# A fixed pattern for the first stage, and three units of the second WKV in its tail

## The chip, the cores and the metric

The kernel runs on one core of one Trainium2 chip. The core has TensorE (PE in the rows), VectorE (DVE), ScalarE (ACT), GpSimd (POOL) and SyncE (SP), each with a queue of its own that is worked through in order, and DMA engines. Engines wait for each other by semaphores. The metric is the time of the program on the device in microseconds. Three runs took 1117.11 to 1117.55 us, the median is 1117.34.

## The reference, cut to what matters

Two layers, each x = x + FFN(WKV(x, side, side)). Batch 4, 512 steps, 512 channels.

```python
def _bi_wkv(r, k, v, w, u, time_emb):        # k = v = the side input
    tf = sigmoid(sum(time_emb))
    decay = exp(-exp(w)) * (0.5 + 0.5 * tf)
    ek = exp(minimum(k, 30.0)); ekv = ek * v
    # forward and backward scans over time: a = a * decay + ekv, b = b * decay + ek
    euk = exp(minimum(u + k, 30.0))
    num = nf + nb - ekv + euk * v
    den = df + db - ek + euk
    return sigmoid(r) * (num / maximum(den, 1e-8)) * (0.8 + 0.2 * tf)
```

The first FFN is a mixture: softmax over 16 experts, the best two per token, each silu(t w1') * (t w3') times w2', and a shared expert of the same form with 704 inner channels. The second FFN quantises its two weight matrices to three values, clip(round(w / mean|w|), -1, 1), with a norm and a quantisation ahead of each product.

Only sigmoid(r) of the second WKV depends on the first layer. Its ratio num / den needs just the side input, so the kernel works it out long before it is used.

## The kernel before, in words

A unit is one batch and one chunk of 128 channels: 16 units of 128 x 512 a layer, unit u = 4 b + c.

*Prologue.* Decay and factors. It is a block of instructions of its own, and the next block begins when all engines have ended it.

*First stage.* For each unit, SP loads k and x; VectorE clips (`prep_dve`), ACT takes exponentials (`prep_act`), POOL multiplies (`prep_pool`), VectorE makes four scans, four combining operations and `mixed` (`mix_dve`). TensorE turns `mixed` and multiplies it by the gate (`turn`), ACT casts it to a high part (`x_hi`) and copies the turned tokens, POOL makes the low part (`x_lo`). The shared expert goes by batches: six up tiles of 24 matmuls each (`up`), each followed by tanh on ACT (`tanh`), two operations on VectorE (`hidden`), a cast on ACT (`h_hi`) and a subtraction on POOL (`h_lo`); then four down tiles of 18 matmuls (`down`) with evictions (`evict`) from one bank of PSUM. The order is written out: `tiles_of(b, c)` gives up tiles 2c and 2c + 1 of batch b - 1 to unit (b, c) for c below 3, and all four downs of batch b - 1 follow unit (b, 3). TensorE thus does the downs directly ahead of the up tiles of the next batch. In the tail, after the last unit, VectorE chooses the experts (`choose`) and places the rows (`place_rows`), POOL scatters the tokens to the expert slots, and TensorE does the last batch.

*Expert stage.* 47 blocks of 128 rows, three blocks to a unit of the second WKV. Each block has an `up`, a `down`, and high and low parts of its rows on ACT and VectorE. When the expert changes, SP loads the next weights, ACT and POOL split them (lines 909, 915, 868, 872). VectorE also carries, spread over the three blocks of a unit (`part` 0, 1, 2, in `early` and `late`), the unit and one piece of the quantised weights: scaled and clipped below in part 1 (line 1026), clipped above and rounded in part 2 (line 1029); ACT waits for the rounding ahead of its tanh in part 2 and finishes the piece there (`ternary`).

*Last stage.* The second FFN, tile by tile. The change does not touch it.

## Time and profile before

| | before |
|---|---|
| median of three runs | 1117.34 us |
| profiled execution | 1117.92 us |
| its span, first to last instruction | 1116.2 us |
| VectorE busy | 914.1 us, 82% |
| TensorE matmul busy | 797.3 us, 71% |
| ACT busy | 523.1 us |
| POOL busy | 445.3 us |
| mean granted TensorE clock | 0.893 of full speed |

The busy shares are means over stages with different limits. The first stage ends near 373 us, the expert stage near 821, and what follows is the last stage. A term of a sum is therefore read in its own stretch: who waits there, for whom, and how far apart two like instructions stand. Line numbers in the rows are those of the kernel printed above.

### The profile page before, as it was taken

The page shows a single profiled execution, that of the slowest core. Times are in us where ns is not written, and L with a number is a line of the kernel's source. Part 1 is how long each engine was busy: PE and PEld are TensorE (multiplying, and loading weights), DVE is VectorE, ACT ScalarE, POOL GpSimd, SP SyncE. Part 2 cuts the span into 40 slices and gives each one's busy share as a digit, 9 for nine tenths or more (in the row PEclk, how much of TensorE's full clock was granted, in tenths as well). Part 3 has the DMA queues.
Part 4 walks back from the last instruction along what each step waited for, and adds up shares of the span by engine and source line. Part 5 has one row for each costly group of instructions (what it writes and reads, how often), then busy time and mean ns, then how long its engine had stood idle before and what let it go on. Part 6 is the DMA issues. An engine that isn't in the chain of part 4 may idle for free. (4 is left out here: it accounts for less than half of the span.)

```text
span 1116.2 us, 15668 instructions
## 1 busy us (share of the span) xinstructions
PE 797.3 (71%) x3931; PEld 608.9 (55%) x3949; DVE 914.1 (82%) x979; ACT 523.1 (47%) x858; POOL 445.3 (40%) x352
## 2 busy tenths in 40 slices
PE   1018759778999569968967967988823677777764
PEld 1017538557676459857856856878712333333332
DVE  7999994996851199988979988999916999999885
ACT  3335443313211344454344434553304888888874
POOL 3863313403347561447065065452044444552210
PEclk9999879889999779988978988999956788898998
DMA  3326652320034754565454553663156344441111
GB/s 119 99 80 226 246 207 86 132 75 10 20 123 163 267 162 140 167 213 158 156 164 141 199 166 122 223 204 115 40 200 178 75 98 102 104 93 40 38 38 38
DMA packets 66218, 145.82 MB, mean 131 GB/s; under 512 B 7731, under 2 KB 7731, under 8 KB 65907
## 3 DMA queue, kind: packets, MB, share of 16 engines
q1 hardware_dynamic: 56438, 120.02, 32.2%
q0 software_dynamic: 9728, 25.17, 8.9%
q8 instruction: 24, 0.39, 0.1%
q14 instruction: 28, 0.23, 0.1%
HBM read 103.75 MB, written 41.42 MB: 130 GB/s over the span
## 5 line engine op out<-in xcount | busy, mean ns | idle before, releaser
L868 POOL TENSOR_TENSOR wul<-rawu,wuh 128x704 f32 (+1 forms) x64 | 111.9, 1778 | 168.8 <-ACT wuh L909 168.8
L1102 PE MATMUL ps<-wuh,ah 128*128 x376 | 135.5, 360 | 41.6 <-POOL wul L868 37.0
L1102 PE MATMUL ps<-wul,ah 128*128 x376 | 128.6, 342 | 0.0
L1102 PE MATMUL ps<-wuh,al 128*128 x376 | 128.4, 341 | 0.0
L1432 PE MATMUL ps_i<-wq,xqT 128*128 128x512 bf16 x254 | 80.3, 487 | 36.3 <-DVE pre L1379 34.8
L1102 PEld LDWEIGHTS ps<-wuh,ah 128*128 128x128 f32 x376 | 77.1, 205 | 50.7 <-issue 50.5
L934 ACT ACTIVATE gatev<-ps 128x352 f32<-128x352 f32 x47 | 21.8, 464 | 158.7 <-DVE piece L1029 87.5
L872 POOL TENSOR_TENSOR wdl<-rawd,wdh 128x512 f32 (+3 forms) x48 | 66.6, 1414 | 44.9 <-ACT wdh L915 44.9
L662 PE MATMUL ps_u<-xh,s13h 128*128 128x512 f32 (+1 forms) x192 | 79.3, 413 | 0.0
L662 PE MATMUL ps_u<-xl,s13h 128*128 128x512 f32 (+1 forms) x192 | 77.8, 405 | 0.0
L1102 PEld LDWEIGHTS ps<-wul,ah 128*128 128x128 f32 x376 | 77.8, 207 | 0.0
L662 PE MATMUL ps_u<-xh,s13l 128*128 128x512 f32 (+1 forms) x192 | 77.6, 404 | 0.0
L1102 PEld LDWEIGHTS ps<-wuh,al 128*128 128x128 f32 x376 | 77.2, 205 | 0.0
L642 PE MATMUL ps_t<-ident,mixed 128*128 128x128 f32 x64 | 13.5, 347 | 87.3 <-DVE mixed L266 87.3
L1432 PEld LDWEIGHTS ps_i<-wq,xqT 128*128 128x128 bf16 x256 | 29.6, 120 | 82.1 <-issue 67.6
L392 POOL TENSOR_TENSOR hl<-hf,hh 128x512 fp32r<-128x512 f32 (+1 forms) x24 | 32.7, 1365 | 96.9 <-ACT hh L467 96.8
L1475 PE MATMUL ps_z<-wq,hqT 128*128 128x512 bf16 x241 | 56.3, 386 | 16.2 <-ACT hqT L1269 16.1
L1115 PE MATMUL ps_o<-wdh,bh 128*128 x141 | 63.2, 448 | 5.1 <-DVE bl L978 4.7
L675 PE MATMUL ps_y<-s2h,hh 128*128 128x512 f32 x96 | 43.8, 457 | 25.3 <-ACT y_sb L473 24.7
L518 DVE SCALAR_TENSOR_TENSOR th<-th,ps_u 128x512 f32<-128x512 f32 (+1 forms) x24 | 16.4, 682 | 54.7 <-ACT th L460 54.7
L642 PEld LDWEIGHTS ps_t<-ident,mixed 128*128 128x128 f32 x64 | 9.1, 174 | 91.4 <-DVE mixed L266 69.4
L1115 PE MATMUL ps_o<-wdl,bh 128*128 x141 | 58.5, 415 | 0.0
(222 smaller groups left out, 2397.6 us busy)
## 6 DMA issues: line engine op xcount, KB each, us to landing
rawu<-w SPq DMA_DIRECT2D x64, 352.0 KB, 3.5
rows_in<-xslots SPq DMA_DIRECT2D x47, 256.0 KB, 2.9
yslots<-y_sb SPq DMA_DIRECT2D x47, 256.0 KB, 2.5
xslots<-zero SPq DMA_DIRECT2D x9, 1280.0 KB, 7.7
k_in<-kT SPq DMA_DIRECT2D x32, 256.0 KB, 2.9
raw<-wp SPq DMA_DIRECT2D x16, 512.0 KB, 4.8
rawd<-w SPq DMA_DIRECT2D x32, 256.0 KB, 2.9
piece<-wp SPq DMA_DIRECT2D x16, 512.0 KB, 3.8
```

The lines of the kernel that those rows point to most:

```text
L392: pool.tensor_tensor(hl[0:r, f], hf[0:r, f % 2], f32(hh[0:r, f]), ALU.subtract).then_inc(s["h_lo"], 1)
L518: dve.scalar_tensor_tensor(out=th[0:r, f % 2], in0=th[0:r, f % 2], scalar=1.0, in1=ps_u[0:r, f % 2, 0], op0=ALU.add, op1=ALU.mult).then_in ...
L642: last = pe.transpose(ps_t[:, t], m[:, t * P:(t + 1) * P], ident[:])
L662: last = pe.matmul(ps_u[0:r, f % 2, w], l_, r_[:, b % 2, c], start=(c == 0 and i == 0), stop=(c == CK - 1 and i == 2))
L675: last = pe.matmul(ps_y[:], l_, r_, start=(f == 0 and i == 0), stop=(f == SFT - 1 and i == 2))
L868: pool.tensor_tensor(buffer(wul, n, j), rawu[:, j], f32(buffer(wuh, n, j)), ALU.subtract).then_inc(s["pool_lo"], 1)
L872: pool.tensor_tensor(buffer(wdl, n, j)[0:r], rawd[0:r, j], f32(buffer(wdh, n, j)[0:r]), ALU.subtract).then_inc(s["pool_lo"], 1)
L934: act.activation(gatev[:], ps_1[:, p, 0:F], ACT.Tanh, scale=0.5).then_inc(s["tanh"], 1)
L1102: last = pe.matmul(ps[:, p, 0:F], l_[:, p, c], r_, start=(c == 0 and k == 0), stop=(c == CK - 1 and k == 2))
L1115: last = pe.matmul(ps_o[:], l_[0:r, p, f], r_, start=(f == 0 and k == 0), stop=(f == FT - 1 and k == 2))
L1432: pe.matmul(ps_i[:, n * C:(n + 1) * C], xqT[:, t % 2, c], w1q[:, 2 * c + n // 2, (n % 2) * C:(n % 2 + 1) * C], start=c == 0, stop=False)
L1475: last = pe.matmul(ps_z[:], hqT[:, k], w2q[:, k // 2, (k % 2) * C:(k % 2 + 1) * C], start=k == 0, stop=k == IK - 1)
```

## The change

*First stage.* k of units 0 and 1 and x of unit 0 are loaded in the prologue's block, behind its two small loads, and VectorE's clips and ACT's exponentials of unit 0 are made there. `mix_dve` is cut into `mix_scans` and `mix_rest`. Each engine's order for a batch is written out. TensorE alternates up tiles (two of them cut into halves) with the downs of the batch before; VectorE has a tile behind a unit or between its scans and its combining operations; ACT has the evictions one by one. The loads for the sums of absolute weights are issued by ACT. In the last batch two banks take turns for the downs.

*Tail.* Three units of the second WKV (`clip1`, `scans1`, `sums1`, `ratio1`, `exps1`, all products on VectorE) stand between the last batch's up tiles. Their k is loaded once the decay of layer two lies in PSUM, which is the last thing `place_rows` does.

*Expert stage.* It has 13 units instead of 16, so blocks 39 to 46 have none, and pieces alone. ACT scales a piece in part 0 and adds the rounding constant in the same operation; VectorE clips on both sides in part 1. ACT's wait for the rounding is now ahead of `ternary`. The loop over the blocks runs 5 times instead of 6, and 11 blocks instead of 5 are written out behind it.

The core of the diff (`exps1`, `clip1` and the others use the same operations as the units before; `scans1` is as `mix_scans` with its product ahead):

```diff
+                prep_exp(act, 0)
 
             @block.vector
             def _(dve):
+                dve.wait_ge(s["small_in"], 32)
+                prep_dve(dve, 0)
...
+            def exps1(act, u):
+                act.wait_ge(s["l1_clipped"], 2 * u + 1)
+                act.activation(ev[:, 1], ev[:, 1], ACT.Exp).then_inc(s["l1_exped"], 1)
+                act.wait_ge(s["l1_clipped"], 2 * u + 2)
+                act.activation(uv[:, 1], uv[:, 1], ACT.Exp).then_inc(s["l1_exped"], 1)
+
+            def clip1(dve, u):
+                dve.wait_ge(s[f"l1_k{u % 2}"], 16 * (u // 2 + 1))
+                wait(dve, s["l1_step"], 8 * (u - 1) + 6)
+                dve.tensor_scalar(ev[:, 1], k_in[:, u % 2], 30.0, None, ALU.min).then_inc(s["l1_clipped"], 1)
+                dve.tensor_scalar(uv[:, 1], k_in[:, u % 2], u1[:, u:u + 1], 30.0, ALU.add, ALU.min).then_inc(s["l1_clipped"], 1)
...
+            def sums1(dve, u):
+                dve.wait_ge(s["l1_exped"], 2 * u + 2)
+                dve.tensor_tensor(uv[:, 0], uv[:, 1], k_in[:, u % 2], ALU.mult).then_inc(s["l1_uv"], 1)
+                dve.wait_ge(s["l1_step"], 8 * u + 4)
+                dve.scalar_tensor_tensor(out=fw[:, :, 0:T - 1], in0=bw[:, :, 1:T], scalar=decay1[:, u:u + 1],
+                                         in1=fw[:, :, 0:T - 1], op0=ALU.mult, op1=ALU.add).then_inc(s["l1_step"], 1)
+                dve.wait_ge(s["l1_uv"], u + 1)
+                dve.wait_ge(s["l1_step"], 8 * u + 5)
+                dve.tensor_tensor(fw[:], fw[:], uv, ALU.add).then_inc(s["l1_step"], 1)
...
+            def y_bank(b, t):
+
+                return ps_u[:, 0, t // 2] if b == B - 1 and t % 2 else ps_y[:]
...
+                sp.wait_ge(s["held"], 2)
+                load_k1(sp, 0)
+                load_k1(sp, 1)
+                y_out(B - 2, 2)
+                y_out(B - 2, 3)
+                load_k1(sp, 2)
...
+                for b in range(B - 1):
+                    u = CK * (b + 1)
+                    if b:
+                        tanh(b - 1, 5)
+                    x_hi(b, 3)
+                    tokens(b, 3)
+                    if b:
+                        h_hi(b - 1, 5)
+                    prep_act(act, u + 1)
+                    if b == 0:
+                        pieces_hi(CK - 1)
+                    tanh(b, 0)
+                    if b:
+                        evict(b - 1, 0)
+                    x_hi(b + 1, 0)
+                    if b:
+                        evict(b - 1, 1)
+                    prep_act(act, u + 2)
+                    sums(b, 0, 0)
+                    if b:
+                        evict(b - 1, 2)
+                        evict(b - 1, 3)
+                    sums(b, 0, 1)
...
+                    h_hi(b, 0)
+                    x_hi(b + 1, 1)
+                    tanh(b, 1)
+                    if b + 1 == 2:
+                        act.wait_ge(s["abs_summed"], NW)
+                    tokens(b + 1, 0)
+                    prep_act(act, u + 3)
+                    sums(b, 1, 0)
+                    h_hi(b, 1)
+                    tanh(b, 2)
+                    sums(b, 1, 1)
+                    sums(b, 2, 0)
+                    x_hi(b + 1, 2)
+                    h_hi(b, 2)
+                    tanh(b, 3)
+                    tokens(b + 1, 1)
+                    if b < B - 2:
+                        prep_act(act, u + 4)
+                    sums(b, 2, 1)
+                    h_hi(b, 3)
+                    tanh(b, 4)
+                    tokens(b + 1, 2)
+                    sums(b, 3, 0)
+                    sums(b, 3, 1)
+                    h_hi(b, 4)
...
+                tanh(b, 0)
+                for t in range(TT):
+                    evict(b - 1, t)
+                    if t == 2:
+                        exps1(act, 0)
+                h_hi(b, 0)
+                for f in range(1, SFT):
+                    tanh(b, f)
+                    h_hi(b, f)
+                    if f % 2 == 0:
+                        exps1(act, f // 2)
+                for t in range(TT):
+                    evict(b, t)
...
+                    dve.wait_ge(s["x_lo"], NUNIT)
+                    dve.tensor_copy(ps_d[:], decay1).then_inc(s["held"], 1)
+                    dve.wait_ge(s["held"], 2)
...
+                for b in range(B - 1):
+                    u = CK * (b + 1)
+                    if b:
+                        hidden(b - 1, 5)
+                    prep_dve(dve, u + 1)
+                    mix_scans(dve, u)
+                    logits(b)
+                    mix_rest(dve, u)
+                    hidden(b, 0)
+                    prep_dve(dve, u + 2)
+                    mix_scans(dve, u + 1)
+                    mix_rest(dve, u + 1)
+                    prep_dve(dve, u + 3)
+                    mix_scans(dve, u + 2)
+                    hidden(b, 1)
+                    mix_rest(dve, u + 2)
+                    hidden(b, 2)
+                    if b < B - 2:
+                        prep_dve(dve, u + 4)
+                    mix_scans(dve, u + 3)
+                    hidden(b, 3)
+                    mix_rest(dve, u + 3)
+                    hidden(b, 4)
+                b = B - 1
+                hidden(b - 1, 5)
+                logits(b)
+                dve.wait_ge(s["logits_read"], B)
+                choose()
+                hidden(b, 0)
+                place_rows()
+                clip1(dve, 0)
+                scans1(dve, 0)
+                hidden(b, 1)
+                sums1(dve, 0)
+                hidden(b, 2)
+                ratio1(dve, 0)
+                clip1(dve, 1)
+                hidden(b, 3)
+                scans1(dve, 1)
+                hidden(b, 4)
+                sums1(dve, 1)
+                ratio1(dve, 1)
+                clip1(dve, 2)
+                hidden(b, 5)
+                scans1(dve, 2)
+                sums1(dve, 2)
+                ratio1(dve, 2)
...
+                for b in range(B):
+                    up(b, 0)
+                    if b:
+                        down(b - 1, 0)
+                    if b == B - 1:
+                        count()
+                    up_half(b, 1, 0)
+                    if b:
+                        down(b - 1, 1)
+                    up_half(b, 1, 1)
+                    if b:
+                        down(b - 1, 2)
+                    if b < B - 1:
+                        turn(b + 1, 0)
+                    up_half(b, 2, 0)
+                    if b:
+                        down(b - 1, 3)
+                    up_half(b, 2, 1)
+                    up(b, 3)
+                    if b < B - 1:
+                        turn(b + 1, 1)
+                    up(b, 4)
+                    if b < B - 1:
+                        turn(b + 1, 2)
+                    up(b, 5)
+                    if b < B - 1:
+                        turn(b + 1, 3)
+                for t in range(TT):
+                    down(B - 1, t)
...
-                    if part == PER - 1:
-                        act.wait_ge(s["rounded"], u + 1)
...
+                    if part == 0:
+                        scaled(u, p)
                     if part == PER - 1:
                         ternary(u, part_parity(p, part))
-                        exps(u + 1)
+                        if has_unit(u + 1):
+                            exps(u + 1)
+
+                def scaled(m, p):
+                    act.wait_ge(s[f"w_in{p}"], 8 * (m - p) + 16)
+                    act.activation(piece[p][:], piece[p][:], ACT.Copy, bias=ROUND, scale=winv1[:, ds(m)]).then_inc(s["scaled"], 1)
 
                 def ternary(m, p):
+                    act.wait_ge(s["rounded"], m + 1)
...
-                        dve.wait_ge(s[f"w_in{p}"], 8 * (u - p) + 16)
-                        dve.tensor_scalar(piece[p][:], piece[p][:], winv1[:, ds(u)], -1.0, ALU.mult, ALU.max).then_inc(s["scaled"], 1)
-                    if part == 2:
                         dve.wait_ge(s["scaled"], u + 1)
-                        dve.tensor_scalar(piece[p][:], piece[p][:], 1.0, ROUND, ALU.min, ALU.add).then_inc(s["rounded"], 1)
-                        if type(u) is not int or u < NUNIT - 1:
-                            clip(u + 1, 1 - p)
+                        dve.tensor_scalar(piece[p][:], piece[p][:], ROUND - 1.0, ROUND + 1.0, ALU.max, ALU.min).then_inc(s["rounded"], 1)
```

VectorE in the body, where a unit ends and two tiles of the batch before come (th and hf are the two operations of a tile, ev and uv the clips of a unit, fw and bw with ps_d its scans). Before:

```order
L251 SCALAR_TENSOR_TENSOR fw<-bw,decay,fw 128x2x511
L255 TENSOR_TENSOR fw<-fw,uv 128x1024
L259 SCALAR_TENSOR_TENSOR fw<-fw,x_in 128x512
L262 RECIPROCAL fw<-fw 128x512
L266 SCALAR_TENSOR_TENSOR mixed<-fw,unit_out 128x512
L518 SCALAR_TENSOR_TENSOR th<-th,ps_u 128x512
L522 SCALAR_TENSOR_TENSOR hf<-th,ps_u 128x512
L518 SCALAR_TENSOR_TENSOR th<-th,ps_u 64x512
L522 SCALAR_TENSOR_TENSOR hf<-th,ps_u 64x512
```

With the change, two of the tiles of a batch and the unit between them:

```order
L190 SCALAR_TENSOR_TENSOR fw<-ps_d,ev 128x512 x2
L193 SCALAR_TENSOR_TENSOR bw<-ps_d,ev 128x512 x2
L681 SCALAR_TENSOR_TENSOR th<-th,ps_u 128x512
L685 SCALAR_TENSOR_TENSOR hf<-th,ps_u 128x512
L202 SCALAR_TENSOR_TENSOR fw<-bw,decay,fw 128x2x511
L206 TENSOR_TENSOR fw<-fw,uv 128x1024
L210 SCALAR_TENSOR_TENSOR fw<-fw,x_in 128x512
L213 RECIPROCAL fw<-fw 128x512
L217 SCALAR_TENSOR_TENSOR mixed<-fw,unit_out 128x512
L681 SCALAR_TENSOR_TENSOR th<-th,ps_u 128x512
L685 SCALAR_TENSOR_TENSOR hf<-th,ps_u 128x512
L155 TENSOR_SCALAR ev<-k_in 128x512
```

Before, two tiles follow each other and the next unit stands behind both. Now one tile stands between the scans bw and the first combining operation of a unit, and one behind its `mixed`.

ACT at the end of a batch, before (y_sb are the evictions of the downs, xh the cast of a unit, hh that of a tile, th its tanh):

```order
L448 ACTIVATE xh<-mixed 128x512
L452 ACTIVATE tok<-ps_t 128x4x128
L221 ACTIVATE ev<-ev 128x512
L223 ACTIVATE uv<-uv 128x512
L225 ACTIVATE x_in<-x_in 128x512
L227 ACTIVATE x_in<-x_in 128x512
L473 ACTIVATE y_sb<-ps_y 128x512 x4
L448 ACTIVATE xh<-mixed 128x512
```

With the change:

```order
L565 ACTIVATE th<-ps_u 128x512
L578 ACTIVATE y_sb<-ps_y 128x512
L552 ACTIVATE xh<-mixed 128x512
L578 ACTIVATE y_sb<-ps_y 128x512
L162 ACTIVATE ev<-ev 128x512
L164 ACTIVATE uv<-uv 128x512
L169 ACTIVATE x_in<-x_in 128x512
L171 ACTIVATE x_in<-x_in 128x512
L578 ACTIVATE y_sb<-ps_y 128x512 x2
L572 ACTIVATE hh<-hf 128x512
L552 ACTIVATE xh<-mixed 128x512
L565 ACTIVATE th<-ps_u 128x512
```

The four evictions now have the cast of a unit and the exponentials ahead of the last two, and the tanh of the next tile behind them all.

ACT in the tail, with the change (ev and uv at lines 316 and 318 are exponentials of the second WKV):

```order
L565 ACTIVATE th<-ps_u 128x512
L572 ACTIVATE hh<-hf 128x512
L565 ACTIVATE th<-ps_u 128x512
L572 ACTIVATE hh<-hf 128x512
L316 ACTIVATE ev<-ev 128x512
L318 ACTIVATE uv<-uv 128x512
L565 ACTIVATE th<-ps_u 128x512
L572 ACTIVATE hh<-hf 128x512
L565 ACTIVATE th<-ps_u 128x512
L572 ACTIVATE hh<-hf 128x512
L316 ACTIVATE ev<-ev 128x512
L318 ACTIVATE uv<-uv 128x512
```

Before, this place held only tanh and casts of tiles. Now a pair of exponentials, which waits for VectorE's clips, stands ahead of the tanh of tiles 3 and 5.

## Rows read from the trace of the kernel before

**Rows 1.** stretches: start:end length, PE, PEld, DVE, ACT, POOL busy (x), clock, DMA, GB/s.

```profile
72.00:291.00 219.00, 170.96 (x714) 133.40 (x715) 185.03 (x166) 79.82 (x143) 69.47 (x52) 0.90 0.37 130
...
291.00:373.00 82.00, 73.91 (x342) 55.09 (x340) 30.53 (x69) 14.87 (x26) 43.64 (x46) 1.00 0.33 128
...
756.00:821.00 65.00, 54.61 (x289) 47.90 (x288) 58.06 (x75) 19.77 (x37) 4.09 (x3) 0.92 0.18 65
```

**Rows 2.** waits of DVE in the body (us in total, times, longest), and its longest one.

```profile
DVE th L518 <- ACT th L460: 30.5, 5, 12.7
...
178.97 0.69 DVE L518 SCALAR_TENSOR_TENSOR th<-th,ps_u 128x512 f32<-128x512 f32 x1 [12.68 <-ACT th L460]
```

**Rows 3.** DVE in order of time: start, duration, operation: four mixed, two up tiles.

```profile
71.95 0.75 DVE L266 SCALAR_TENSOR_TENSOR mixed<-fw,unit_out 128x512 f32<-128x512 f32 x1
...
136.08 0.68 DVE L518 SCALAR_TENSOR_TENSOR th<-th,ps_u 128x512 f32<-128x512 f32 x1
...
138.72 1.25 DVE L214 TENSOR_SCALAR ev<-k_in 128x512 f32<-128x512 f32 x1
...
152.66 0.75 DVE L266 SCALAR_TENSOR_TENSOR mixed<-fw,unit_out 128x512 f32<-128x512 f32 x1
...
165.54 0.75 DVE L266 SCALAR_TENSOR_TENSOR mixed<-fw,unit_out 128x512 f32<-128x512 f32 x1
...
290.79 0.75 DVE L266 SCALAR_TENSOR_TENSOR mixed<-fw,unit_out 128x512 f32<-128x512 f32 x1
```

**Rows 4.** stretched operations of DVE, and one beside a transfer that POOL issues.

```profile
220.00 3.97 DVE L215 TENSOR_SCALAR uv<-k_in,wu_sb 128x512 f32<-128x512 f32 x1
...
407.19 7.89 DVE L1049 TENSOR_SCALAR fw<-fw 128x512 f32<-128x512 f32 x1
...
893.04 1.29 DVE L1416 TENSOR_SCALAR hq<-hid,quant 128x2048 f16<-128x2048 f32 x1
...
892.51 1.94 POOL L1235 DMA_DIRECT2D x<-b  x1
```

**Rows 5.** the start: SP issues k_in, DVE clips it, DVE begins the scans.

```profile
5.52 0.33 SPq L206 DMA_DIRECT2D k_in<-kT  x1
...
8.29 0.43 DVE L214 TENSOR_SCALAR ev<-k_in 128x512 f32<-128x512 f32 x1 [2.55 <-DMA k_in<-kT]
...
12.35 1.21 DVE L244 TENSOR_TENSOR_SCAN fw<-ps_d,ev 128x512 f32<-128x512 f32 x1
```

**Rows 6.** the tail: DVE mask, counts, last row of placing; ACT tanh of a tile, last eviction.

```profile
304.15 0.42 DVE L558 TENSOR_TENSOR mask<-chosen 128x256 bf16<-128x256 f32 x1
...
306.60 0.17 DVE L564 COPY count<-ps_l 128x16 f32<-128x16 f32 x1 [2.03 <-PE ps_l L692]
...
318.90 0.17 DVE L609 COPY winv<-wmean 128x16 f32<-128x16 f32 x1
...
338.28 0.60 ACT L460 ACTIVATE th<-ps_u 128x512 f32<-128x512 f32 x1 [4.84 <-PE ps_u L662]
...
370.14 0.60 ACT L473 ACTIVATE y_sb<-ps_y 128x512 f32<-128x512 f32 x1 [4.68 <-PE ps_y L675]
```

**Rows 7.** expert stage: DVE first scans of two triples, PE begin of two blocks, line 1026.

```profile
757.80 2.33 DVE L1004 TENSOR_TENSOR_SCAN fw<-ps_d,ev 128x512 f32<-128x512 f32 x2
...
778.47 1.21 DVE L1004 TENSOR_TENSOR_SCAN fw<-ps_d,ev 128x512 f32<-128x512 f32 x1
...
438.44 0.60 PE L1084 MATMUL ps_x<-ident,rows_in 128*128 128x128 f32 x4
...
445.14 0.60 PE L1084 MATMUL ps_x<-ident,rows_in 128*128 128x128 f32 x4
...
L1026 DVE TENSOR_SCALAR piece<-piece,winv 128x1024 f32<-128x1024 f32 x16 | 16.8, 1050 | 0.0
```

**Rows 8.** the end of the expert stage: PE first matmul of down 45, ACT last eviction.

```profile
807.44 0.79 PE L1115 MATMUL ps_o<-wdh,bh 128*128 x1 [3.14 <-DVE bl L978]
...
817.65 0.60 ACT L904 ACTIVATE y_sb<-ps_o 128x512 f32<-128x512 f32 x1 [2.57 <-PE ps_o L1115]
```

485 lines of the change are left out of this document (265 added, 220 removed).

## The prediction

> **What bounds the kernel now.** Read the table of stretches first. From 72 to 291 us VectorE is busy for 185 of 219 us, more than any other engine; from 291 to 373 TensorE is busy for 73.9 of 82 and VectorE for 30.5 [rows 1]. So the first WKV with the shared expert has a VectorE-bound body and a TensorE-bound tail. Then the list of waits of VectorE in the body: all 30.5 us of its idleness stand before line 518, the SiLU of an up tile, in 5 waits; the longest, 12.7 us, begins when a unit's `mixed` is done and ends when ACT's tanh arrives, because TensorE did the previous batch's four down tiles ahead of the up tile [rows 2]. The rest is VectorE's own work: from `mixed` of unit 3 (71.95) to that of unit 15 (290.79) are 218.8 us for 12 units and 16 up tiles [rows 3]. A unit nobody disturbs takes 165.54 - 152.66 = 12.88 us, 12.75 without the logits copy; two tiles take 138.72 - 136.08 = 2.64, so 1.32 each. 12 x 12.75 + 16 x 1.32 = 174.1; with the idle 30.5 that is 204.6, and the missing 14 us are VectorE operations stretched by POOL [rows 3, 4].
>
> In the expert stage a triple of blocks with its unit repeats at 778.47 - 757.80 = 20.67 us on VectorE, while TensorE's own block is 445.14 - 438.44 = 6.70, 20.1 for three [rows 7]. VectorE leads by half a microsecond where no weights change; where they do, the chain ACT, POOL, TensorE rules.
>
> **Part 1, the start (-3.0).** `k_in` of unit 0 is issued at 5.52 and VectorE can clip at 8.29: 2.8 us [rows 5]. Now it is third on SP in the first block, issued near 1.8 and landed near 4.6. The clips (0.8) go ahead of the small chain of 1.4 us, the block ends near 7.1, POOL's product takes 1.3, and the scans begin near 8.5 instead of 12.35. The clips of unit 1 now follow the scans (0.9). Net -3.0, bounds -1 and -4.
>
> **Part 2, the body (-23.9).** The up tiles now spread over the next batch's units, downs between ups, evictions one by one on ACT. I walked one batch with the row durations (an up tile 0.60 + 4.84 = 5.44 for 24 matmuls [rows 6], so 4.1 for the 18 of a down; 0.6 per ACT operation) from the moment `mixed` of its last unit is ready. The split of x ends at 4.4, up tile 0 at 9.9, the downs end at 14, 20.8, 27.6 and 35.7. VectorE does unit 8 until 16.8, tile 0, unit 9 until 31, the scans of unit 10 until 36.4, then wants tile 1, whose tanh stands on ACT behind the eviction of down 3 (36.3): ready at 38.2. Two waits remain per batch: 1.8 there, and 1.3 at the start, where ACT's cast of tile 4 stands ahead of the tanh of tile 5. TensorE needs 6 x 5.44 + 4 x 4.1 + 4 x 1.3 = 54 us a batch against VectorE's 59, so it stays hidden. Idle: -30.5 + 3.6; two batches have both waits, 2.6 for the first ones, and 1.0 left of the second ones once VectorE is itself later by the stretching. Stretching: the same POOL operations (8 products, 4 splits of x, 6 of h a batch) now meet a VectorE that is never idle, and two h splits a batch follow tiles placed just ahead of the combining operations; I take 17 us instead of 14, ends 10 and 46. Sum -23.9. The low end 10 is the 14 less some chance of better places; the high end is every unit stretched in three places by what is seen below (3 x 1.28).
>
> The row for such stretching: 0.48 us of work took 3.97 at 220.00, and 0.43 took 7.89 at 407.19, in both cases across several POOL operations in a row [rows 4]. The Trainium skill (SBUF — State Buffer, "Who interferes with whom") says that a VectorE operation with two SBUF inputs or in a two-port mode and a POOL operation exclude each other for the whole instruction, whoever comes first. By that rule one meeting would cost at most the rest of one POOL operation, 1.3 us, and the sum would be 17 or less; the row at 407.19 disagrees in size, since one operation waited through more than one.
>
> **Part 3, the tail (+11).** T is the end of the last `mixed` (291.54 before). Before, the last eviction ends at 370.74, T + 79.2 [rows 3, 6]. Now VectorE gets, between the six tiles, three units of the second WKV: 12.75 plus two products of 0.6 less 0.35 (a max in place of a multiply) = 13.6 each. Its row: mask at T + 13.9 (before 304.57 - 291.54 = 13.0, plus 0.9 of waiting for tanh), tile 0 until 15.2, the counts at 16.1, placing the rows 12.5 (306.60 to 319.07) until 28.7 [rows 6]. Only then may SP load k, so 2.9 us of waiting: 31.9. Clips and scans 38.1, tile 1 39.5, sums 42.8, tile 2 44.1, ratio 48.6, clips 49.4. Here ACT's exponentials of unit 1 stand ahead of the tanh of tile 3: 1.5 us. Tile 3 52.3, scans 57.4, tile 4 58.7, sums and ratio 66.4, clips 67.2, the same 1.5 us, tile 5 70.1. ACT and POOL split it by 72.1. TensorE has waited for it since about 61, does the rest of down 0 and downs 1 to 3, 4.1 each, plus some 2 us at the lower clock after its wait (a first matmul after a wait of 3.14 us shows 0.79) [rows 8]: 87.6, eviction 88.3. That is 9.1 later than T + 79.2; sums met by POOL's h splits add 2. Without the units the tail would be hidden by TensorE as before: it holds 74 us of work in 82 [rows 1]. Bounds +4 (tiles end as TensorE wants them) and +18 (each combining operation stretched). VectorE's unit 2 (until T + 85) and POOL's last eleven scatters (T + 86) end beside the evictions. Queued behind ACT's new waits for the clips are the tanh and cast of the next tile, and TensorE waits for those.
>
> **Part 4, the experts (-13.6).** (a) The scaling moves from VectorE (line 1026, 0.66 start to start when undisturbed, 1050 ns mean) to ACT. A triple falls to 20.0 on VectorE, so TensorE's 20.1 rules: -0.57 in some 22 undisturbed blocks, 7 triples: -4.2. ACT's extra 1.05 per triple lies in its waits. (b) ACT's tanh no longer waits for the rounding in each third block, and VectorE has one operation fewer to be stretched: -2, ends 0 and -8. (c) Blocks 39 to 46 have no unit; 7 x (6.89 - 6.70) = -1.3. (d) The end: down 45 started at 807.44 after 3.14 us for VectorE's bl, which stood behind the scans, and the last eviction ran until 818.25 [rows 8]. Without the unit bl is ready near 804, the down starts when eviction 44 is through (805.0), ends 807.4, turn, split and last down take 4.1, eviction 812.1: -6.1. Unrolling 11 blocks instead of 5 behind the loop I take as nothing; the first six are written out already.
>
> The last stage is untouched. Sum -3.0 - 23.9 + 11.1 - 13.6 = -29.4. The profiled execution took 1117.92 (span 1116.2), so 1088.5, and the median of the runs is 0.6 lower: **1088**.
>
> **The rivals.**
> - *The tail costs nothing*: tiles 3 to 5 are not held up, down 0 follows tile 5 at once. For it: VectorE idles 51 of the 82 us now. Against: 31.9 us pass before the first unit can begin, and 3 x 13.6 + 5 x 1.32 = 47 after that give T + 79 for VectorE at best. 1088 - 10 = 1078.
> - *Stretching eats the body's gain*: POOL's operations meet VectorE's combining ones in every unit. For it: every such row in the first batch is stretched, and the 3.97. Against: units at 152.66 to 165.54 are not stretched at all. 1088 + half of the way from 17 to 46 = 1103.
> - *Slower*: the tail's clips and maxima wait for POOL's scatters. There are 32, back to back in runs of 3 or 4, about 5 us a run; if each of 3 operations in 3 units waits for a run, as line 1049 did for splits, that is 9 x 4 = 36 us on the chain: 1124. It decides from 3.3 us per operation on. Against: line 1416, a like operation, takes 1.29 us while POOL issues a transfer beside it, and it is POOL's that is long (1.94) [rows 4].
> - *The pattern does not do what it says*: the batch ends in TensorE waits again, the 12.7 us comes back once per batch on ACT's queue. 1088 + 20 = 1108.
>
> **Chances.** Forecast 0.58, tail free 0.12, stretching 0.18, pattern fails 0.06, slower 0.06 (with what I have not thought of). Range 1074 to 1106. What lies within 0.2% of the median, 2.2 us, I count as no change: 0.02. Faster 0.93, slower 0.05.
>
> **What would show it.** Waits of VectorE between the fourth and the last `mixed`: under 8 us, and the last `mixed` near 265 (if it is past 280, part 2 is wrong). Operations there: combining ones at a mean near 1.6 us. In the tail, the last eviction 85 to 92 us after the last `mixed`, with TensorE waiting about 10 us for POOL's last hl; `k_in` awaited about 3 us. Expert stage from its first matmul to its last: 12 to 15 us shorter, of which 6 to 8 behind block 38; triples at 20.1 to 20.2. The forecast is wrong if the tail is longer by over 18 us, or the scatters stretch the clips.

## The result, and the profile after

| | before | after |
|---|---|---|
| median of the runs shown together | 1117.44 us (4 runs) | 1109.53 us (4 runs, 1109.02 to 1110.65) |
| ratio of the runs, 95% interval | | 0.9926 [0.9911, 0.9940] |
| span of the profiled execution | 1116.2 us | 1107.3 us |
| VectorE, ACT, POOL busy | 914.1, 523.1, 445.3 us | 914.0, 543.6, 457.1 us |

The changed kernel is faster, by 0.7%, 8 us. The forecast was 29.4 us, and the time lies above its range of 1074 to 1106. Where the 8.9 us of the two spans come from is read at five marks: `mixed` of unit 3, the last `mixed` (T is its end), the last eviction of the shared expert, and the first rows of the expert stage and of the last stage. The rows are like these of VectorE; first the changed kernel's last `mixed`, its first row in the expert stage and in the last stage:

```profile
276.46 0.75 DVE L217 SCALAR_TENSOR_TENSOR mixed<-fw,unit_out 128x512 f32<-128x512 f32 x1
...
372.46 0.09 DVE L1298 MEMSET hid<- 128x32 f32 x1 [8.89 <-PEq L362]
...
812.58 0.15 DVE L1600 TENSOR_SCALAR wh<-wscale 128x1 f32<-128x1 f32 x1 [5.90 <-PEq L942]
```

and the two stage marks of the kernel before:

```profile
373.27 0.09 DVE L1065 MEMSET hid<- 128x32 f32 x1 [22.02 <-PEq L275]
...
820.73 0.15 DVE L1370 TENSOR_SCALAR wh<-wscale 128x1 f32<-128x1 f32 x1 [2.69 <-PEq L717]
```

| part | forecast | measured | how |
|---|---|---|---|
| start, to `mixed` of unit 3 | -3.0 | -1.5 | 70.42 against 71.95 [rows 3] |
| body, units 4 to 15 | -23.9 | -12.8 | 276.46 - 70.42 = 206.0 against 218.8 |
| tail, last `mixed` to last eviction | +11.1 | +13.8 | T + 93.0 against T + 79.2 |
| turn to the next stage | 0 | -0.3 | 2.2 against 2.5 |
| expert stage | -13.6 | -7.3 | 440.1 against 447.5 |
| last stage | 0 | -0.8 | 294.7 against 295.5 |
| sum | -29.4 | -8.9 | |

So the whole first stage, whose body and start had given 14.3 us, ends 0.8 us earlier than before: the tail takes 13.8 of it back. The parts are those of one profiled execution of each kernel. Seven runs below keep this first stage up to the last `mixed`; their bodies took 201.0 to 209.6 us, so the gain of the body lies between 9 and 18 us. Most of that spread is one wait, the one of 7.9 us shown below, which took 3.8 to 9.3 us in the eight profiles. The tail hardly varies, 92.8 to 93.6 us in the seven profiles with three units in it. Stretches of the changed kernel, columns as in [rows 1]:

```profile
72.00:277.00 205.00, 165.63 (x713) 128.61 (x712) 185.80 (x163) 79.56 (x142) 76.18 (x52) 0.90 0.41 139
277.00:372.00 95.00, 78.10 (x341) 57.70 (x339) 71.83 (x109) 18.11 (x32) 46.63 (x46) 0.91 0.31 119
```

VectorE does in 205 us of body what took 219; the tail holds 71.8 us of VectorE instead of 30.5 and is 13 us longer than the one of [rows 1], and TensorE's granted clock there is 0.91, not 1.00.

The table ends the tail at TensorE's last eviction, but in both kernels POOL's last scatter lies nearer to what the next stage waits for. After and before:

```profile
366.39 0.96 POOL L494 DMA_INDIRECT xslots<-tok,slot  x1 [0.30 <-issue]
...
367.34 0.96 POOL L412 DMA_INDIRECT xslots<-tok,slot  x1 [0.30 <-issue]
```

The expert stage begins 5.1 and 5.0 us after the end of these. In the sixteen profiles of this document it never begins less than 4.9 us after the last scatter: 4.9 to 5.1 in twelve, with the last eviction 2.2 to 3.5 us back, and 5.3 to 5.5 in beforeact, early0, early1 and best1, with the eviction 0.8 to 1.4 back. By these distances it is the scatters that end the tail in the twelve, and the eviction in the four; no run varies the one alone.

**The body.** VectorE's waits there, and the longest, answering to [rows 2]:

```profile
DVE th L681 <- ACT th L565: 16.0, 5, 7.9
```

```profile
141.68 1.06 ACT L583 ACTIVATE junk<-raw 128x1024 bf16<-128x1024 f32 x1 [3.79 <-DMA raw<-wp]
...
142.74 0.61 ACT L572 ACTIVATE hh<-hf 128x512 fp32r<-128x512 f32 x1
143.26 0.57 ACT L565 ACTIVATE th<-ps_u 64x512 f32<-64x512 f32 x1
...
143.86 0.68 DVE L681 SCALAR_TENSOR_TENSOR th<-th,ps_u 64x512 f32<-64x512 f32 x1 [7.87 <-ACT th L565]
```

Of 30.5 us of waits 16.0 are left, not 3.6. The longest, 7.9 us, ends with a tanh that stood on ACT behind the last sum of absolute weights. In the stretch from 88 to 146 us the group of these sums shows what held ACT:

```profile
L583 ACT ACTIVATE junk<-raw 128x1024 bf16<-128x1024 f32 x16 | 16.9, 1055 | 15.3 <-DMA raw<-wp 14.3 <-ACT junk L583 1.0
```

ACT stood 14.3 us for the pieces, each of which it now issues itself, behind a sum, since there are two buffers. In the kernel before, SP issued them and ACT stood 5.9 us. No run changes the issuing engine alone.

### The profile page after: what moved, and what is told of

The parts are those of the page before. It is cut to its first block and busy times, and to the rows that moved or that the text cites. A ratio compares the mean times of both kernels' runs of the same rounds, so it can differ in the third digit from the quotient of the medians.

```text
span 1107.3 us, 15542 instructions
## 1 busy us (share of the span) xinstructions
PE 795.9 (72%) x3948; PEld 609.1 (55%) x3949; DVE 914.0 (83%) x964; ACT 543.6 (49%) x874; POOL 457.1 (41%) x352
## 5 line engine op out<-in xcount | busy, mean ns | idle before, releaser
L867 PE MATMUL ps_u<-xh,s13h 128*128 128x512 f32 (+1 forms) x192 | 84.2, 439 | 40.3 <-DVE hf L685 20.3
L1662 PE MATMUL ps_i<-wq,xqT 128*128 128x512 bf16 x256 | 69.1, 431 | 33.3 <-DVE pre L1609 32.2
L867 PE MATMUL ps_u<-xl,s13h 128*128 128x512 f32 (+1 forms) x192 | 81.1, 422 | 0.0
L867 PE MATMUL ps_u<-xh,s13l 128*128 128x512 f32 (+1 forms) x192 | 80.9, 422 | 0.0
L1705 PE MATMUL ps_z<-wq,hqT 128*128 128x512 bf16 x256 | 66.5, 419 | 13.8 <-ACT hqT L1499 13.8
L1160 ACT ACTIVATE gatev<-ps 128x352 f32<-128x352 f32 x47 | 21.8, 463 | 110.8 <-PE ps L1332 97.5
L867 PEld LDWEIGHTS ps_u<-xh,s13h 128*128 128x128 f32 (+1 forms) x192 | 38.4, 200 | 55.9 <-DVE hf L685 37.2
L1207 DVE TENSOR_TENSOR al<-ps_x,ah 128x512 fp32r<-128x512 f32 x47 | 31.7, 674 | 45.3 <-ACT ah L1118 45.2
L1662 PEld LDWEIGHTS ps_i<-wq,xqT 128*128 128x128 bf16 x256 | 26.7, 108 | 70.8 <-issue 49.4
L1132 ACT ACTIVATE y_sb<-ps_o 128x512 f32<-128x512 f32 x47 | 28.1, 598 | 73.9 <-PE ps_o L1345 73.9
L1473 POOL TENSOR_TENSOR rstd<-msv,half 128x1 f32<-128x1 f32 x16 | 13.9, 869 | 110.5 <-ACT msv L1524 110.5
```

Of the source, the lines that this page charges most:

```text
L867: last = pe.matmul(ps_u[0:r, f % 2, w], l_, r_[:, b % 2, c], start=(c == 0 and i == 0), stop=(c == CK - 1 and i == 2))
L1662: pe.matmul(ps_i[:, n * C:(n + 1) * C], xqT[:, t % 2, c], w1q[:, 2 * c + n // 2, (n % 2) * C:(n % 2 + 1) * C], start=c == 0, stop=False)
L1705: last = pe.matmul(ps_z[:], hqT[:, k], w2q[:, k // 2, (k % 2) * C:(k % 2 + 1) * C], start=k == 0, stop=k == IK - 1)
```

## The experiments

All are judged beside the kernel before, run in the same rounds (1116.8 to 1118.6 us). Single executions of one kernel differ by 2.5 to 9.7 us, so totals are told from medians. Parts are told from one profiled execution each. A *block* below goes from one `gatev` row of VectorE to the next. The blocks are put together in four groups, with the duration of each group as the sum of its blocks (counted from 0): 22 calm ones, in which no POOL split of weights runs or, in blocks 2, 8 and 14, only the end of one (1.2 to 3.9 us); 14 with such splits (0, 1, 7, 11, 12, 19 to 21, 27 to 29, 33, 34, 36); blocks 13 and 37; and the last nine (38 to 46).

| kernel | scaling on | 22 calm | 14 with weights | 13 and 37 | 38 to 46 | stage |
|---|---|---|---|---|---|---|
| before | VectorE | 152.9 | 179.8 | 22.1 | 73.7 | 447.5 |
| after | ACT | 149.9 | 184.1 | 21.8 | 66.0 | 440.1 |
| after2 | ACT | 149.3 | 182.0 | 21.8 | 64.8 | 436.8 |
| beforeact | ACT | 149.9 | 183.1 | 28.1 | 71.0 | 450.7 |
| early0 | ACT | 149.5 | 183.2 | 27.9 | 66.0 | 445.5 |
| early1 | ACT | 149.5 | 180.3 | 27.8 | 65.6 | 441.8 |
| dvescale | VectorE | 153.0 | 179.4 | 21.9 | 63.7 | 436.1 |
| dvescale2 | VectorE | 152.7 | 179.0 | 21.9 | 63.7 | 436.1 |
| dvenowait | VectorE | 152.3 | 186.1 | 27.0 | 63.3 | 447.0 |
| actwait | ACT | 151.4 | 182.8 | 21.0 | 66.2 | 439.6 |
| best1 | VectorE | 152.2 | 179.8 | 22.7 | 67.9 | 441.2 |
| best2 | VectorE | 152.7 | 179.7 | 22.1 | 67.9 | 441.4 |
| best2x | VectorE | 153.5 | 179.2 | 22.1 | 67.9 | 441.9 |
| best2act | ACT | 149.8 | 183.0 | 28.0 | 67.2 | 447.0 |
| best2actx | ACT | 149.2 | 180.5 | 28.0 | 67.2 | 443.7 |

What a stage has beyond its groups, 18 to 19 us, lies ahead of block 0.

### How many units in the tail: early0, early1

```
-        EARLY = 3
+        EARLY = 0        # early1: EARLY = 1
-            LOOPS = PER * NV // (2 * PER)
+            LOOPS = (PER * NV - 1) // (2 * PER)
```

Loads, exponentials and VectorE's steps of the units left out go too. The line on LOOPS puts blocks 36 to 41 back into the loop, as in the kernel before.

> The changed kernel, but all 16 units of the second WKV in the expert stage and none in the tail of the shared expert. Theory (the trace of after): T, the end of the last mixed, stays at 277; in the tail TensorE stood 10.2 us before the downs of the last batch, for the sixth tile that VectorE had behind two units. Without units the last eviction comes at T + 79 instead of T + 93.0, so the expert stage begins 14 us earlier, near 358.5. Its last blocks carry a unit again: it takes 447 to 448 us instead of 440.1. Time 1109.5 - 14 + 7.3 = 1103. Rival (the fixed pattern itself, with the previous batch's downs between the up tiles and ACT's evictions, makes the tail long): the last eviction stays near T + 90 and the time is about 1115.

Measured: 1105.04 us (ratio 0.9887 [0.9864, 0.9910]). Its last `mixed` ends at 277.86, its last eviction at

```profile
362.44 0.60 ACT L579 ACTIVATE y_sb<-ps_u 128x512 f32<-128x512 f32 x1 [3.92 <-PE ps_u L885]
```

so T + 85.2: neither the T + 79 of the theory nor the T + 90 of the rival. Of the 13.8 us that the tail got longer, the three units are 7.8 and the pattern itself is 6.0. Up to the start of the next stage, which is what the time sees, it is T + 86.0 here against T + 95.2 after and T + 81.7 before: 9.2 for the units and 4.3 for the pattern. The expert stage, 445.5, is 5.4 us longer without the early units. The table shows where: blocks 13 and 37 are 6.1 longer, and the last nine take 66.0 us in both, though in early0 they carry their units. The last block and its turn to the next stage, in the kernel before and in early0:

```profile
805.49:820.73 15.24, 8.65 (x22) 6.20 (x22) 8.92 (x11) 2.63 (x4) 0.00 (x0) 0.65 0.13 52
...
797.85:809.43 11.58, 5.01 (x21) 3.65 (x22) 8.32 (x11) 2.67 (x5) 0.00 (x0) 0.98 0.17 68
```

VectorE does the end of its last unit in both, 8.9 and 8.3 us of work, and TensorE waits for `bl` twice, 3.1 and 1.5 us before, 2.4 and 1.5 in early0. But there the granted clock is 0.98 instead of 0.65, the matmuls of the two downs stand 0.23 us apart instead of 0.43, and the block is 3.7 us shorter.

Where the 6.0 are: waits of TensorE in this tail, and four stretches of TensorE.

```profile
PE ps_y L885 <- POOL hl L475: 3.9, 2, 2.7
PE ps_u L867 <- POOL xl L469: 2.0, 1, 2.0
```

```profile
282.30:289.70 7.40, 7.37 (x26) 5.97 (x26) 5.96 (x14) 0.56 (x3) 3.46 (x7) 0.77 0.00 1
...
344.70:353.40 8.70, 8.64 (x22) 5.91 (x22) 0.00 (x0) 0.60 (x1) 6.70 (x8) 0.61 0.54 210
353.40:362.40 9.00, 9.00 (x36) 6.34 (x36) 0.00 (x0) 1.20 (x2) 3.89 (x5) 1.00 0.53 204
```

The first up tile of the last batch now waits 2.0 us for the split of x (before, four down tiles lay there) and then runs at a granted clock of 0.77: 7.4 us where the same tile takes 5.8 at 1.00 (best2, below). The last h splits stand on POOL behind scatters: 3.9 us against 0.6 before. After that wait the mean clock is 0.61, between its levels of 1.2 and 2.4 GHz, and 22 matmuls take 8.7 us; at the 0.25 each of the next row they would take 5.5. That is 2.0 + 1.6 + 3.3 + 3.2 = 10.1, less the five waits of 0.7 for evictions that the second bank of PSUM saves: 6.6, where 6.0 were measured.

> The changed kernel with one unit in the tail instead of three. Theory: VectorE has slack in the tail for one unit, not for three; the last eviction at T + 79 to 82, the expert stage begins 12 us earlier; blocks 45 and 46 still have no unit, so the end of the stage keeps its 5 to 6 us and only six blocks become 0.2 us longer. 1109.5 - 12 + 1.2 = 1099. Rival (every unit in the tail costs the same there): a third of 14 us, so the stage begins 9 us earlier: 1102. Rival (the tail is long whatever VectorE does): 1110.

Measured: 1103.36 us (0.9888 [0.9864, 0.9911]); T = 275.43, last eviction T + 85.7, expert stage 441.8. The tail holds one unit for nothing (85.7 against 85.2), and the last nine blocks take 65.6 us, where early0 has 66.0 and the changed kernel 66.0. It is the three together that cost 7.8 us; the rival of a third each falls. The time forecast, 1099, was too low because I had counted on T + 79 to 82.

### The sums of absolute weights: sumslate

```
                     tokens(b + 1, 2)
-                    sums(b, 3, 0)
-                    sums(b, 3, 1)
                     h_hi(b, 4)
```

They go to two places in the next pattern, behind eviction 0 and ahead of eviction 2.

> The changed kernel with the last four sums of absolute weights, which ACT does in one go at the end of the first pattern (behind loads that it issues itself), moved into the next pattern. Theory: the 7.9 us in which VectorE waited before the last tile of the first batch were ACT's waiting for these loads; they go, the last mixed comes 7 us earlier (269.5 instead of 276.5) and the time is 1102.5. Rival (TensorE or the next tile is late anyway): the wait stays at 4 us or more, or another of the size appears within the next batch, and the time is 1106 to 1109.

Measured: 1102.57 us (0.9869 [0.9847, 0.9890]).

```profile
138.00 0.68 DVE L683 SCALAR_TENSOR_TENSOR th<-th,ps_u 64x512 f32<-64x512 f32 x1 [1.18 <-ACT th L565]
...
272.10 0.75 DVE L217 SCALAR_TENSOR_TENSOR mixed<-fw,unit_out 128x512 f32<-128x512 f32 x1
```

The wait of 7.9 became 1.2, the same as in the next batch (1.18), so the last four sums with their loads were its cause. (The run moves sums and loads together; ACT's waits for all the loads fell from 14.3 to 9.4 us.) The last `mixed` came 4.4 us earlier, not 7: a wait in the next batch grew from 2.0 to 3.2, and operations of VectorE were stretched 1.3 us more. In the six profiles with this edit the wait is 1.2 us each time and the body takes 199.5 to 202.0 us, so the edit also takes most of the spread out of it.

### The scaling: dvescale, beforeact, after2, dvescale2

```
-                        dve.wait_ge(s["scaled"], u + 1)
-                        dve.tensor_scalar(piece[p][:], piece[p][:], ROUND - 1.0, ROUND + 1.0, ALU.max, ALU.min)...
+                        dve.tensor_scalar(piece[p][:], piece[p][:], winv1[:, ds(u)], -1.0, ALU.mult, ALU.max)...
+                    if part == 2:
+                        dve.wait_ge(s["scaled"], u + 1)
+                        dve.tensor_scalar(piece[p][:], piece[p][:], 1.0, ROUND, ALU.min, ALU.add)...
```

ACT loses `scaled` and gets back its wait for the rounding ahead of the tanh.

> The changed kernel with the scaling of the quantised weights back on VectorE and ACT's tanh again waiting for the rounding in every third block; three units in the tail as before. As the prediction had it (moving the scaling to ACT gives 4.2 us in undisturbed blocks and 2 in the others): 1109.5 + 6 = 1115.5. Rival (from the traces: 22 undisturbed blocks got 3.0 us shorter, the 16 blocks in which weights change 4.1 us longer, because ACT has the scaling in the queue ahead of its casts and POOL's next run then starts at once and holds VectorE): 1108 to 1109.5, with the undisturbed triples back at 20.67 and the weight changes shorter by 3 to 4.

Measured: 1108.88 us (0.9930 [0.9908, 0.9951]), no slower than the changed kernel. The table shows why: back on VectorE, the calm blocks are 3.1 us longer and the 14 with weights 4.7 shorter.

> The kernel before with only the scaling moved to ACT (and the wait for the rounding gone), nothing else changed. As the prediction had it: -4.2 - 2 = 6 us faster, 1111. From dvescale: undisturbed blocks 3 us shorter, switching blocks 4.6 to 5 longer, so the expert stage is 447.5 + 1.5 to 2.5 = 449 to 450 and the time 1117 to 1120, no faster.

Its edit is the reverse one, on the kernel before. Measured: 1115.95 us (0.9975 [0.9962, 0.9988]): 2.6 us faster, so my expectation of no gain was wrong, and so was the 6 of the prediction. Its groups moved as foreseen (calm -3.0, with weights +3.3), and blocks 13 and 37 became 6.0 longer, 18.3 and 9.8 us. Its profiled execution was its slowest of twelve, 4 us above the median, so the groups do not show where the 2.6 us come from.

The expectation of after2 calls the two durations of blocks 13 and 37 levels that occur whatever the kernel. The sixteen profiles say otherwise. Together the two blocks take 27.8 to 28.1 us in all five with the scaling on ACT, ACT's tanh not held, and at most one unit in the tail; 27.0 in dvenowait; and 21.0 to 22.7 in the other ten. Kernels profiled twice agree within 0.1 us. What happens in them is told with best2act.

> The changed kernel as it is, on the same chip and in the same rounds as the next three: 1109.5. Single executions of one kernel have differed by up to 7 us here (dvescale 1104.3 to 1111.8), and two blocks of the expert stage, 13 and 37, took 15.4 or 18.2 and 6.5 or 9.7 us whatever the kernel, so that differences under 3 us need medians side by side.

Measured: 1108.87 us (0.9916 [0.9897, 0.9935]).

> dvescale once more, beside the changed kernel. Without the two blocks with two levels, its profile and that of the changed kernel differ by +3.1 us in the 22 undisturbed blocks and by -4.7 in 14 of those with weight changes. If that is the whole of it: 1108, 1 to 2 us below the changed kernel. As the prediction had it: 6 above it, 1115.5.

Measured: 1105.62 us (0.9901 [0.9874, 0.9928]), executions from 1103.2 to 1112.9: the intervals overlap. In the changed kernel the move of the scaling is worth nothing that can be told.

### Which half of that edit costs: dvenowait, actwait

dvenowait is dvescale without one line:

```
-                    if part == PER - 1:
-                        act.wait_ge(s["rounded"], u + 1)
```

> The run dvescale without ACT's wait for the rounding ahead of its tanh: scaling on VectorE, ACT free. It tells which half of the edit costs the 4.6 us that the 16 blocks with weight changes lost. Theory 1 (ACT's 1.1 us of scaling in front of its casts costs it): expert stage 436, switching blocks 201 as in dvescale. Theory 2 (without the wait ACT delivers its casts earlier, POOL's runs follow each other without a gap and hold VectorE longer): switching blocks 204 to 206, stage 439 to 440.

Measured: 1110.66 us (0.9925 [0.9902, 0.9948]). The times of the runs do not set it apart from dvescale (0.9930 and 0.9901); its profile does, by 10.9 us of expert stage: the 14 blocks went from 179.4 to 186.1, blocks 13 and 37 from 21.9 to 27.0. Block 1 is the clearest. POOL and VectorE in dvescale:

```profile
399.86 5.23 POOL L1100 TENSOR_TENSOR wdl<-rawd,wdh 128x512 f32 x3 [3.66 <-ACT wdh L1143]
405.05 6.53 POOL L1096 TENSOR_TENSOR wul<-rawu,wuh 128x704 f32 x4
415.13 3.78 POOL L1100 TENSOR_TENSOR wdl<-rawd,wdh 128x512 f32 x3 [3.55 <-ACT wdh L1143]
...
403.98 7.89 DVE L1285 TENSOR_SCALAR fw<-fw 128x512 f32<-128x512 f32 x1
...
412.99 0.41 DVE L1231 TENSOR_SCALAR ev<-k_in 128x512 f32<-128x512 f32 x1
413.32 0.47 DVE L1232 TENSOR_SCALAR uv<-k_in,unit_u 128x512 f32<-128x512 f32 x1
```

and in dvenowait:

```profile
402.95 6.54 POOL L1096 TENSOR_TENSOR wul<-rawu,wuh 128x704 f32 x4
409.45 4.56 POOL L1100 TENSOR_TENSOR wdl<-rawd,wdh 128x512 f32 x3
...
411.38 1.50 DVE L1229 TENSOR_SCALAR ev<-k_in 128x512 f32<-128x512 f32 x1
412.79 1.50 DVE L1230 TENSOR_SCALAR uv<-k_in,unit_u 128x512 f32<-128x512 f32 x1
```

With ACT held, POOL pauses 3.55 us between its runs and the two clips take 0.41 and 0.47. Without the wait ACT casts at once, POOL's next run follows without a gap, and they take 1.50 each. Block 1 is 17.5 us here, 14.9 in all six profiles in which VectorE scales and ACT is held, and 15.8 in all eight in which ACT scales and is not held.

> The changed kernel, scaling on ACT, but in every third block ACT's tanh waits for VectorE's clip of the next unit, which stands in VectorE's row where the rounding stood before: ACT is held as it was. Theory (casts that ACT delivers earlier put POOL's runs end to end, and these hold VectorE): the undisturbed blocks stay at 149.9 us, the 14 blocks with weight changes fall from 184.1 towards 180, the time is 2 to 4 us below the changed kernel, 1106. Rival (what costs is ACT's 1.1 us of scaling itself ahead of its casts): no gain, 1109.5 or up to 2 more.

```
+                    if part == PER - 1 and has_unit(u + 1):
+                        act.wait_ge(s["clipped"], 2 * u + 3)
                     act.wait_ge(s["up_done"], i + 2)
```

Measured: 1107.67 us (0.9903 [0.9881, 0.9925]), within the spread of after2. In the profile both theories hold in part. Blocks 1 and 7 fell from 15.8 and 10.6 to 14.5 and 9.8: these were POOL's runs end to end. Blocks 12, 27 and 33 stayed at 16.5, 11.9 and 10.9, against 15.7, 11.3 and 9.9 in dvescale: in these a weight change meets the scaling, and ACT's 1.1 us stands between the weight casts and the cast `ah` of the rows. And the calm blocks lost 2.1 us, since the held ACT delays them.

### Together: best1, best2, best2act

best1 is early1, sumslate and dvescale at once.

> One unit in the tail, the last four weight sums in the second pattern, scaling back on VectorE with ACT's wait for the rounding: the three edits of early1, sumslate and dvescale at once, on the changed kernel. If their gains add up by stages (profiled: tail and experts 7.9 with 442 instead of 440 for the stage, sums 3.7, scaling 4.0 in the expert stage), the span is 1107.3 - 8.7 - 3.7 - 4.0 = 1091 and the time 1092.5. Rival (the gain of the scaling's move is lost where units fill blocks 39 to 44 again): 1096.

Measured: 1097.46 us (0.9819 [0.9798, 0.9840]). The body kept its gain (last `mixed` at 270.1), but the expert stage took 441.2, no less than the 441.8 of early1: nearer the rival. Against early1 its blocks 13 and 37 are 5.0 us shorter, the calm ones 2.7 and the last nine 2.3 longer.

best2 adds two edits in the tail:

```
-                at_row = [0, 6, 10, 13, 16, 19, 21]
+                at_row = [0, 12, 15, 18, 20, 21, 21]
...
+                    if b == B - 1:
+                        down(b - 1, 0)
                     up(b, 0)
-                    if b:
+                    if 0 < b < B - 1:
                         down(b - 1, 0)
```

> best1, with two edits in the tail alone: the first down tile of the previous batch goes ahead of the last batch's first up tile, and POOL issues its scatters earlier (12 instead of 6 ahead of the first h split). Theory for the 6.0 us by which a tail without units is longer than before (T + 85.2 against T + 79.2): TensorE stands 2.0 us for the split of x, does the first up tile in 7.3 instead of 5.4 us after it, and stands 2.1 and 2.7 us for h splits that are queued behind scatters. If so the last eviction comes at T + 80 instead of T + 85.7 and the time is 5 us below best1, 1087. Rival (these waits only move, because TensorE's work in the tail is what bounds it): T + 84, 1091.

Measured: 1091.21 us (0.9755 [0.9734, 0.9776]), 6.2 below best1. Last `mixed` until 271.37, last eviction at

```profile
348.24 0.60 ACT L579 ACTIVATE y_sb<-ps_u 128x512 f32<-128x512 f32 x1 [3.91 <-PE ps_u L887]
```

which is T + 77.5. The first up tile, and the last three downs:

```profile
279.30:285.10 5.80, 5.78 (x25) 4.43 (x24) 5.08 (x12) 0.00 (x0) 0.07 (x1) 1.00 0.01 1
...
333.60:348.20 14.60, 14.51 (x57) 10.13 (x57) 0.00 (x0) 1.80 (x3) 10.63 (x12) 1.00 0.62 239
```

TensorE's waits for h splits are 1.5 us in sum, the clock is 1.00 in both. So the 6.0 us of the pattern were waits of TensorE and the clock after them, and not a bound of its work. Of the 8.2 us against best1 5.8 reach the next stage (T + 81.0 against T + 86.8): it now begins 3.5 us after the last eviction and 4.9 after the last scatter, where best1 has 1.1 and 5.3.

> best2 with the scaling on ACT, as the changed kernel has it. Same question in the shorter kernel: 1091 + 1 to 2 = 1092.5 if the weight changes eat the gain, 1085 by the prediction.

Measured: 1094.56 us (0.9790 [0.9773, 0.9807]). Repeated side by side:

> best2 once more, beside best2act in the same rounds. If the scaling on ACT costs there what the ratios of the two calls say (0.9755 against 0.979): 1091, and best2act 3 to 4 us above it.

> best2act once more, beside best2. 1094.5 if the move of the scaling costs 3 to 4 us here; 1091 if the two calls differed only by their spread; 1085 by the term of the prediction.

Measured: best2 1091.05 (0.9772 [0.9748, 0.9796]), best2act 1094.27 us (0.9789 [0.9764, 0.9814]). Side by side the means are 1091.5 and 1093.7, 2.1 us apart with a standard error of 1.3, and the intervals overlap. Over both calls, of which the first had the two on different chips, they are 1091.3 with a standard error of 0.5 (9 executions) and 1094.2 with 0.6 (10): the move of the scaling to ACT costs 2 to 3 us here.

The table has the cost in blocks 13 and 37. With the scaling on ACT the calm blocks are 2.9 and 4.3 us shorter in the two pairs, the 14 with weights 3.3 and 1.3 longer, the last nine 0.7 shorter, and these two blocks 5.9 and 6.0 longer. Block 13 in best2:

```profile
496.40 6.64 POOL L1100 TENSOR_TENSOR wul<-rawu,wuh 128x704 f32 x4
505.66 2.51 POOL L1104 TENSOR_TENSOR wdl<-rawd,wdh 128x512 f32 x2 [2.62 <-ACT wdh L1147]
...
497.07 6.51 DVE L1267 TENSOR_SCALAR piece<-piece 128x1024 f32<-128x1024 f32 x1
503.51 0.41 DVE L1235 TENSOR_SCALAR ev<-k_in 128x512 f32<-128x512 f32 x1
```

and in best2act:

```profile
497.75 6.66 POOL L1100 TENSOR_TENSOR wul<-rawu,wuh 128x704 f32 x4
504.38 3.88 POOL L1104 TENSOR_TENSOR wdl<-rawd,wdh 128x512 f32 x3
...
498.45 8.69 DVE L1235 TENSOR_SCALAR ev<-k_in 128x512 f32<-128x512 f32 x1
```

It is block 1 again. Held ACT leaves POOL a pause, and the clip takes 0.41 us in it. Free ACT has the next casts ready, POOL's seven operations follow each other, and the clip is held for 8.7 us. In block 37 the two clips take 1.7 and 1.9 us instead of 0.4 and 0.5. With three units in the tail block 37 has no clips at all, because the unit they belong to is gone: it takes 6.2 us in the changed kernel.

best2 is faster than both kernels: 2.3 to 2.5% than the one before, and 1.6% than the changed one (1091.1 against 1108.9).

## Why the prediction missed

**Part 1** (-3.0, measured -1.5). The scans begin at 8.41, as forecast (8.5). The step that failed is the net: POOL's products of unit 1 moved too, to 14.04 to 18.21 us, beside the combining operations of unit 0, and the prediction had no term for that.

```profile
8.41 1.22 DVE L190 TENSOR_TENSOR_SCAN fw<-ps_d,ev 128x512 f32<-128x512 f32 x1 [1.27 <-POOL ev L180]
...
14.99 2.10 DVE L206 TENSOR_TENSOR fw<-fw,uv 128x1024 f32<-128x1024 f32 x1
17.12 1.63 DVE L210 SCALAR_TENSOR_TENSOR fw<-fw,x_in 128x512 f32<-128x512 f32 x1
```

In the kernel before these two took 1.23 and 0.69: 1.8 us.

**Part 2** (-23.9, measured -12.8) failed in one step: "I walked one batch with the row durations". The walk was of a later batch, and its two waits came out at 2.0 and 1.2 us, as forecast (1.8 and 1.3). The first batch is not like it. ACT carries the 16 sums there and issues 14 of their loads, which the walk left out; they cost a wait of 7.9. 3.0 more arise at the first up tile, which TensorE begins only at 79.54, when POOL's last weight split is ready. Together that is 10.9 of the 11.1 us that are missing. The stretching was about right in size: combining operations of units 4 to 15 in the changed kernel, then in the one before (mean ns):

```profile
L202 DVE SCALAR_TENSOR_TENSOR fw<-bw,decay,fw 128x1022 f32<-128x1022 f32 x12 | 17.2, 1432 | 0.1
L206 DVE TENSOR_TENSOR fw<-fw,uv 128x1024 f32<-128x1024 f32 x12 | 21.9, 1825 | 1.2
L210 DVE SCALAR_TENSOR_TENSOR fw<-fw,x_in 128x512 f32<-128x512 f32 x12 | 11.2, 934 | 0.4
```

```profile
L251 DVE SCALAR_TENSOR_TENSOR fw<-bw,decay,fw 128x1022 f32<-128x1022 f32 x12 | 17.0, 1413 | 0.4
L255 DVE TENSOR_TENSOR fw<-fw,uv 128x1024 f32<-128x1024 f32 x12 | 16.5, 1374 | 1.3
L259 DVE SCALAR_TENSOR_TENSOR fw<-fw,x_in 128x512 f32<-128x512 f32 x12 | 8.3, 692 | 0.4
```

These grew by 8.5 us, and the two clips, which are met less now (means of 666 and 683 ns, before 796 and 1075), gave most of it back. Over all operations of units 4 to 15 the excess over each one's shortest duration rose by 2.7, forecast 3. The rival that stretching eats the gain is out. The one at 1108, that the pattern doesn't do what it says and a wait comes back on ACT's queue, came nearest in time, but is true of one batch of three. The slower one is out too: the clips of the tail's units took 0.42 to 0.51 us beside POOL's scatters.

**Part 3** (+11.1, measured +13.8) looks near, and that is luck: two of its steps missed in opposite directions. The units were forecast at 11.1 and cost 7.8 (9.2 up to the next stage); the step "Without the units the tail would be hidden by TensorE as before" failed, since early0 has 6.0 us there without any. I had taken TensorE's 74 us of work for its bound and left out that the new order exposes the split of x and puts h splits behind scatters, each with a lower clock after it. The prediction also ended the tail at the last eviction and took the scatters to end beside it; the stage begins 5 us after the last scatter (T + 90.1 after, T + 76.8 before). (In the walk 28.7 and 2.9 make 31.6, not 31.9; the first clip came at T + 33.6.) TensorE's wait for the last h split was forecast near 10 us, and this is it:

```profile
352.67 0.79 PE L885 MATMUL ps_y<-s2h,hh 64*128 64x512 f32 x1 [10.18 <-POOL hl L474]
```

**Part 4** (-13.6, measured -7.3). (c) and (d), the last blocks and the end, were forecast at 7.4, and the last nine blocks became 7.7 shorter. That the absent units gave this is not shown: early0 has all its units and the same 66.0 us, with a clock of 0.98 in its last block, where the kernel before has 0.65. (a) gave 3.0 in the 22 undisturbed blocks against 4.2, since in three of them, all part 2 of a unit, VectorE now waits 0.3 to 0.7 us. (b) failed: "ACT's tanh no longer waits for the rounding" was priced at -2, ends 0 and -8, and the other 16 blocks became 4.1 us longer; the rest of the sum, 0.7, lies ahead of block 0. A wait that goes was taken for a gain without asking what the freed engine triggers: ACT's casts, then POOL's runs, which hold VectorE. The line of block 1 in the changed kernel, to be laid beside dvenowait's:

```profile
406.71 6.54 POOL L1096 TENSOR_TENSOR wul<-rawu,wuh 128x704 f32 x4
413.21 4.28 POOL L1100 TENSOR_TENSOR wdl<-rawd,wdh 128x512 f32 x3
...
405.63 7.91 DVE L1282 TENSOR_SCALAR fw<-fw 128x512 f32<-128x512 f32 x1
...
414.87 1.49 DVE L1232 TENSOR_SCALAR uv<-k_in,unit_u 128x512 f32<-128x512 f32 x1
```

The range failed with these steps. The bound of -1 for part 1 held, the ends of part 2 (10 and 46) were bounds of the stretching alone and held no cost of the first batch, and for (b) no end above zero was given.

What stays open: why the clip of block 13 is let through after 6.4 us in after, after2 and sumslate (15.6 us for the block) and only after 8.7 in the five kernels named above, though POOL's seven operations follow each other in both; what of the last nine blocks is the units and what the clock; and why the runs have the kernel before 2.6 us faster with the scaling on ACT, while its one profile has the expert stage 3.2 longer, 6.0 of it in blocks 13 and 37 as in best2act.

## What to carry to other kernels

A fixed order that is walked through once must be walked through for every batch that differs, and first of all for the one that carries one-off work: here ACT stood 14.3 us for loads that it issued itself, against 5.9 when SP did. Before a wait is taken off an engine, ask what it will issue earlier and whom that holds. And a gap of TensorE is priced with what follows it, since here 2 us of waiting cost 1.6 more at the lower clock, and 3.9 cost 3.2 more.
